# Spreading x0 pair by pair in 2 KB packets, with the late weights loaded behind chunk 1's rows

**Profile.** How to read it: one execution, slowest core, us unless ns; L and a number is a source line. 1 busy time by engine, 2 the same in 40 slices (tenths; PEclk the granted TensorE clock), 3 DMA queues, 4 the chain that set the end, 5 groups by cost and what they waited for, 6 DMA issues and landing times.

```text
span 126.6 us, 1094 instructions; the slowest of 8 cores (122.2 to 126.6 us)
## 1 busy us (share of the span) xinstructions
PE 100.6 (79%) x374; PEld 67.4 (53%) x374; DVE 79.5 (63%) x83; ACT 63.1 (50%) x82; POOL 78.0 (62%) x49
## 2 busy tenths in 40 slices
PE   0039759994840299999955999999999999999992
PEld 0014159982210285955533677666676876766660
DVE  1000094995790025199955898999989899993301
ACT  4001544768500707100899969886998936330200
POOL 1878770578891941930538997789768999910000
PEclk9999977999999559999999999999999999999959
DMA  2797048269997001399997000000000000000000
GB/s 33 248 303 206 6 80 258 29 136 226 254 204 178 6 5 26 51 203 232 220 203 254 3 0 0 5 0 0 0 0 0 0 0 0 0 5 0 0 0 0
DMA packets 4053, 10.67 MB, mean 84 GB/s; under 512 B 1226, under 2 KB 2219, under 8 KB 3644
## 3 DMA queue, kind: packets, MB, share of 16 engines
q1 hardware_dynamic: 3408, 10.45, 33.6%
q0 software_dynamic: 640, 0.16, 1.8%
HBM read 10.44 MB, written 0.16 MB: 84 GB/s over the span
## 4 chain that ended last, share of the span: by engine, by line
PE 60%; POOL 12%; DMA 10%; ACT 9%; issue 6%; DVE 1%; DVEq 0%
PE psum L699 20%; PE psum L689 18%; POOL gat L358 12%; PE psum L707 10%; DMA gat<-table_dram,index 9%; PE psum L662 5%; PE psum L669 3%; ACT high L425 3%; ACT left_rows L410 2%; PE psum L781 2%; ACT psum L462 2%; PE psum L712 2%; DMA ids_sb<-ids_dram 1%; DVE logit L599 1%; ACT left L452 1%
## 5 line engine op out<-in xcount | busy, mean ns | idle before, releaser
L366 POOL TENSOR_TENSOR low<-prod,high 128x1024 fp32r<-128x1024 f32 x21 | 50.0, 2399 | 17.8 <-ACT high L425 17.7
L582 DVE TENSOR_TENSOR prod<-spread,psum 128x1024 f32<-128x1024 f32 x31 | 36.7, 1214 | 2.9 <-ACT psum L462 2.9
L699 PE MATMUL psum<-high,high_w_L 128*128 128x512 f32 x58 | 24.9, 429 | 10.1 <-ACT high L425 10.1
L689 PE MATMUL psum<-prod,w_sb 128*128 128x512 f32 x60 | 28.5, 598 | 2.4 <-DVE prod L556 1.9
L425 ACT ACTIVATE high<-prod 128x1024 fp32r<-128x1024 f32 x21 | 21.9, 1054 | 12.2 <-DVE prod L582 11.8
L358 POOL DMA_INDIRECT gat<-table_dram,index x20 | 20.9, 1046 | 10.3 <-issue 5.5
L699 PE MATMUL psum<-high,low_w_L 128*128 128x512 f32 x58 | 23.3, 402 | 0.0
L707 PE MATMUL psum<-low,high_w_L 128*128 128x512 f32 x58 | 21.6, 453 | 0.0
L699 PEld LDWEIGHTS psum<-high,high_w_L 128*128 128x128 f32 x58 | 11.1, 192 | 16.2 <-issue 9.2
L689 PEld LDWEIGHTS psum<-prod,w_sb 128*128 128x128 f32 x60 | 10.9, 189 | 13.0 <-issue 9.8
L536 DVE TENSOR_TENSOR prod<-left,psum 128x512 f32<-128x512 f32 (+3 forms) x15 | 12.2, 860 | 5.2 <-PE psum L669 5.1
(11 more groups left out here) (46 smaller groups left out, 82.6 us busy)
## 6 DMA issues: line engine op xcount, KB each, us to landing
spread<-x_rows SPq DMA_DIRECT2D x8, 320.0 KB, 8.4
spread<-x_rows SPq DMA_DIRECT2D x8, 192.0 KB, 5.2
spread<-w_split_dram SPq DMA_DIRECT2D x1, 1024.0 KB, 5.9
spread<-x_rows SPq DMA_DIRECT2D x8, 128.0 KB, 3.6
spread<-w_split_dram SPq DMA_DIRECT2D x1, 896.0 KB
w_sb<-w_dram SPq DMA_DIRECT2D x2, 384.0 KB
w_sb<-w0a_dram SPq DMA_DIRECT2D x1, 512.0 KB, 5.0
spread<-w0b_dram SPq DMA_DIRECT2D x1, 512.0 KB, 6.3
```

The lines of the kernel that those rows point to most:

```text
L366: pool.tensor_tensor(low[:, h, :, :], prod[:, RING_AT[item] % RING, :, :], high[:, h, :, :].bitcast(F32), ALU.subtract).then_inc(pool_low, 1)
L582: dve.tensor_tensor(to, spread[:, c, g, :].unsqueeze(1).to_broadcast([P, 2, N]), x[c][:, :, :], ALU.mult).then_inc(prod_done, 1)
L689: last = pe.matmul(z[c], w_sb[kind][:, at + t, :], prod[:, RING_AT[item] % RING, t, :], start=starts and t == 0, stop=ends and t == 1)
L699: pe.matmul(z[c], v[kind][:, at + t, :], high[:, h, t, :], start=starts and t == 0 and v is high_w, stop=False)
```

**Starting point.**

| what | before |
|---|---|
| time, median of 3 runs | 129.21 us (127.93 to 130.04) |
| the profiled execution's own time | 128.81 us |
| its span, slowest core (core 2) | 126.6 us |
| spans of the 8 cores | 122.2 to 126.6 us |
| busy: PE, DVE, ACT, POOL | 79%, 63%, 50%, 62% |
| DMA: bytes, packets | 10.67 MB, 4053 |
| packets under 2 KB, under 8 KB | 2219, 3644 |

**Task.**

```python
# per row of the batch: e is 39 fields x 16 dims
e = jnp.stack([tbl_f[ids[:, f]] for f in range(39)], axis=1)
x0 = xk = e
for idx, (W, b) in enumerate(params):          # 3 layers of 128 outputs
    z = jnp.einsum('bhd,bkd,hks->bsd', x0, xk, W) + b[None, :, None]
    z = jax.nn.relu(z)
    if idx != 2:
        xk = z[:, :64, :]; direct.append(z[:, 64:, :])
    else:
        direct.append(z)
z = jnp.sum(jnp.concatenate(direct, axis=1), axis=-1)
h = jnp.maximum(jnp.concatenate([z, dense_ctx], axis=1) @ W_top1 + b_top1, 0.0)
h = jnp.maximum(h @ W_top2 + b_top2, 0.0)
y = h @ W_top3
```

**Change tried.** Each pair of `spread` is loaded by one transfer over all 128 partitions, in packets of one 2 KB row, in the order of the pairs. Before, a piece of two, three or five pairs was loaded by four transfers, one for each quadrant, with packets of 4, 6 or 10 KB. For each chunk this makes 10 transfers of 256 KB where there were 12. `PIECES` has more entries, so VectorE waits for chunk 0's pairs in smaller steps. The issuing engine waits for all of chunk 1's gathers before it starts the late weights (the whole weights of L2 and the small ones of the tower). What is computed stays the same.

```diff
-PIECES = ((0, 2), (2, 5), (5, 10))
+PIECES = ((0, 1), (1, 2), (2, 3), (3, 5), (5, 7), (7, 10))
...
             def load_spread(c, p):
-                at, end = PIECES[p]
-                for q in range(FPT):
-                    row = x0_dram[c, GAT * q + at:GAT * q + at + 1, 0:1]
-                    sp.dma_start(spread[q * QUAD:(q + 1) * QUAD, c, at:end, :].rearrange("p g n -> p (g n)"),
-                                 bass.AP(row.tensor, row.offset, [[0, QUAD], [1, (end - at) * N]])
+
+                for g in range(*PIECES[p]):
+                    row = x0_dram[c, g:g + 1, 0:1]
+                    sp.dma_start(spread[:, c, g, :],
+                                 bass.AP(row.tensor, row.offset, [[GAT * N, FPT], [0, QUAD], [1, N]])
                                  ).then_inc(spread_in[c][p], 16)
...
             for p in range(len(PIECES)):
                 load_spread(0, p)
+
+            for n, (at, end) in enumerate(GROUPS):
+                sp.wait_ge(gathered[1][n], 16 * (end - at))
             sp.dma_start(w_sb["L2"][:, :, :], w2).then_inc(whole_in, 16)
...
-                dve.wait_ge(spread_in[0][0], 16 * FPT)
+                dve.wait_ge(spread_in[0][0], 16)
...
-                    for p in range(len(PIECES)):
-                        dve.wait_ge(spread_in[1][p], 16 * FPT)
-                for p, (at, _) in enumerate(PIECES):
+                    for p, (at, end) in enumerate(PIECES):
+                        dve.wait_ge(spread_in[1][p], 16 * (end - at))
+                for p, (at, end) in enumerate(PIECES):
                     if item == (0, "L1", at):
-                        dve.wait_ge(spread_in[0][p], 16 * FPT)
+                        dve.wait_ge(spread_in[0][p], 16 * (end - at))
```

**After the run.** New time over old: 1.188, so slower.

| | before | after |
|---|---|---|
| time, median | 129.5 us | 153.25 us |
| ratio to before | | 1.188 (95% interval 1.176 to 1.200) |
| spans of the 8 cores | 122.2 to 126.6 us | 147.6 to 151.1 us |
| granted clock, mean of a core | 0.946 to 0.959 | 0.873 to 0.897 |
| PE busy (slowest core) | 100.6 us | 100.0 us |

What follows compares the result with a forecast made beforehand. TensorE's wait for chunk 1's gathered rows was taken as the bound where the change acts. Rows 4 us earlier plus 0.6 us of clock made 4.6 us on the slowest core, giving 124.7 us, range 122.5 to 127.5.

Steps and rivals of the forecast that it cites:

- TensorE waits there for chunk 1's gathered rows: Where the change acts, TensorE waits for chunk 1's gathers; their rows would land about 4 us earlier, everything behind following.
- my sum: Gain on the slowest core: 4 us from earlier gathered rows plus 0.6 us from less low clock, 4.6 us.
- taking 0.5 MB out of the traffic: Weights leave the DMA traffic ahead of chunk 1's last gather: about 2.5 us at 192 GB/s.
- taking turns with smaller packets: If gather and spread packets alternate on an engine, 2 KB spread packets delay chunk 1's gathers less: 1 to 2 us.
- A shorter pause also spares the low clock, 0.6 us: Chunk 1's left transposes and matmuls ahead on TensorE: half the clock loss, about 1 us, not every core; 0.6 counted.
- 2 KB packets should not cost bandwidth: Spread loads in 2 KB packets lose no rate, since top weights in 1 and 2 KB packets ran at 309 GB/s.
- VectorE is no obstacle, since each pair now comes by itself: VectorE's waits for spread pairs would not hold up the gain, the first pair coming sooner.
- My way to the slower side: Chunk 1's 2 KB spread load at 150 GB/s takes 17 us, not 12, giving about 130 us; slower overall 0.07.
- Everything behind follows: All work behind chunk 1's gathered rows would come earlier with them, by about 4 us.

**Why the prediction was wrong.**

I had forecast 124.7 us from 129.2 us, with 7% for slower. It measured 153.25 us.

**The cause.** The merged transfer, one over all 128 partitions for each pair, is the main cause of the loss. It reads x0 through a pattern with 4 (the quadrants) outermost, then 32 repeats, then the row. Such a transfer ran on 4 of the 16 DMA engines: while only spread rows moved, the DMA share was 0.26 and the rate 101 GB/s; before, with four transfers and 32 outermost, they were 1.00 and 212 GB/s. Three experiments show it as the main cause. With the 4-outermost pattern alone put into the kernel before, packets of 4 to 10 KB and weights in place, it took 155.45 us. With 2 KB packets and the late weights moved, but four transfers with 32 outermost, it took 128.95 us, a ratio of 0.997 (0.993 to 1.001). And with 2 outermost in place of 4, the share halved to 0.13, the rate to 50 GB/s, and the kernel took 203.69 us (a single run). The Trainium skill, page "DMA: Bandwidth & Descriptors", section "Why a DMA increments its semaphore by 16 and not by 1", states this rule: the number of engines is the largest up to 16 that divides the size of the slowest dimension, other than 1, of both access patterns, and on the queues of SP and ACT these are the lowest-numbered ones. Here the destination has 128 and the source 4, which gives 4; with 2 in the source it gives 2. The traces agree on the number, with 4.2 and 2.1 engines busy on average. Which engines these are the share does not tell; the two transfers of a pair at 2 outermost did not run side by side on different ones.

**How it reached the end.** Chunk 1's 2.6 MB landed 31 us after the first issue (57.08 to 88.2 us in core 2), where it had taken 15 us, so VectorE stood for 29.5 us where it had stood 2.9 us. With chunk 1's load alone put back, the kernel took 137.85 us: of the 23.8 us lost, 15.4 are this load. The other 8.4 us come most likely from chunk 0's slow load; the timeline shows the way, but no run put that load alone back. VectorE waited 7.9 us in all for chunk 0's rows, yet its last product of chunk 0's layer L1 still came 6.0 us sooner than before, so these waits were not the loss. The queue was: an issue took 2.5 us in place of 0.4, and the 80 KB store of chunk 1's x0, behind spread rows and weights, took 7.3 to 7.7 us in place of 2.4. In the run with chunk 1's load put back, that load therefore began 6.9 us later than before. The wait that the change puts ahead of the late weights held nothing up: in core 2 chunk 1's gathers had landed by 37 us, and the queue let the weights go at 42.5.

**"TensorE waits there for chunk 1's gathered rows": right, and it was the wrong place to stop.** I had said that these rows would land 4 us earlier. In core 2 their copy started at 35.6 us in place of 40.9, 5.3 us sooner, of which 1.3 us were an earlier start of the whole stretch: 4.0 us are left, just my number. Chunk 0's last product of L1 came 6.0 us sooner, or 4.7 us without the earlier start, against the 4.6 us of my sum. That is luck, since the reasons that I gave don't carry it. From issue to landing, the gather that this copy waits for took 9.2 us before (median of the cores). With the late weights alone moved it took 8.4 us, so taking 0.5 MB out of the traffic was worth 0.8 us and not 2.5. With 2 KB packets alone it took 9.0 us, so taking turns with smaller packets was worth 0.2 us at most, and not 1 to 2 us. With the 4-outermost pattern alone, old packets and weights in place, it took 6.4 us, and in the whole change 5.3 us. So most of the gain came from the very pattern that made the loss, most likely because it leaves 12 of the 16 engines free of spread rows; that reason is argued and not isolated.

**"A shorter pause also spares the low clock, 0.6 us": right where I looked, and lost in the new pause.** In core 2, TensorE's idle time ahead of chunk 1's left transposes and the four matmuls before them shrank from 7.3 to 1.8 us, the granted clock there was 1.00 where it had been 0.50 to 0.58, and the 16 transposes took 1.97 us in place of 3.22. But from 70 to 85 us the granted clock was 0.50, its lower level of 1.2 GHz, after VectorE's wait had left TensorE idle, and the first four matmuls behind this pause took 2.04 us, as they had behind the pause before.

**"2 KB packets should not cost bandwidth": nearly right.** With 2 KB packets alone, from four transfers with 32 outermost, chunk 1's rows ran at 191 GB/s beside 212, and the kernel took 130.11 us (ratio 1.005). Those rows landed 1.3 us later, and VectorE then waited for them in seven of the eight cores. The 309 GB/s at which the tower's weights ran was no proof for rows that are read 32 times over, but the conclusion held to half a per cent.

**The step that failed** is "VectorE is no obstacle, since each pair now comes by itself", together with a bandwidth that I judged by packet size alone. I put the merging of the transfers at nothing, and took for granted that one transfer over 128 partitions uses the engines as four over 32 do. It used four, and VectorE waited 37.4 us for pairs. My way to the slower side had the right place, chunk 1's load, but at 150 GB/s and by the packet size; the rate was 101 GB/s, and it held for chunk 0's load too, so even that case, at 130 us, fell 23 us short. Two of its terms were also misread. The load took 15 us from first issue to last landing before the change, not 12. And the 2.9 us for which VectorE waits for ScalarE are not the slack of the rows: they landed at 66.6 us and were used at 67.8, so they had 1.2 us.

**"Everything behind follows" left out the other user of the queue.** The transfers of one queue are issued in order. In core 2, VectorE's last copy of chunk 1's left transposes ended 4.8 us sooner (44.1 against 48.9 us), but the store behind it was issued at 49.5 us, no sooner than before (49.3), and then took 5 us longer: it stood behind chunk 0's backlog. So none of the 5 us won at the gathers reached chunk 1's load.

**What to carry to other kernels.**

Before you merge transfers, look at the outermost dimension of both access patterns, the source's above all: here a broadcast over quadrants put 4 there, and four engines did the work of sixteen. The DMA share told it here: it stood at 4/16 or 2/16 for as long as the load moved alone, which is an engine count and not a shared bandwidth limit. When you price a slower load, look at two things: when its last row is needed, and every small transfer that the same queue issues behind it.

**What the runs showed of the hardware that I had not expected.**

- The rate follows the outermost size: 4 gives a share of 0.26 and 101 GB/s, 2 gives 0.13 and 50 GB/s; about 25 GB/s for one engine. With 16 engines busy the same rows move at 191 to 212 GB/s, 12 to 13 GB/s for one. So four times the engines gave about twice the rate, and a DMA share of 1.00 did not mean that each engine moved what it could. What held the sixteen back was not tested.
- A queue with a backlog holds its issuer: 2.5 us for each 256 KB transfer where an issue costs 0.4 us. A small transfer is held as well: the one of 1 KB for `bt_sb` was 2.30 us in issue in core 2. With the 4-outermost pattern in three large transfers for a chunk, their issue took only 1.76 us together, and the hold fell on what came behind: the same 1 KB transfer was 12.29 us in issue (core 1).
- Gathers of 64-byte rows beside spread rows were hardly sensitive to the packet size of their neighbours (9.0 against 9.2 us) and little to 0.5 MB less traffic (8.4 us). They were sensitive to the 4-outermost pattern of their neighbours (6.4 us).
